# Two-layer graph network on eight cores: a new order of the stages in the last block

**Profiler page.** One profiled execution on the slowest core, in us unless ns is written; L12 is line 12 of the kernel. 1 busy time (PEld: TensorE's weight loads), 2 busy tenths in 40 slices (PEclk: granted clock), 3 DMA queues, 4 the chain that ended last, 5 costly groups with the idle time before them and its releaser, 6 DMA issues. The chain is left out here.

```text
span 359.7 us, 7388 instructions; the slowest of 8 cores (356.1 to 359.7 us)
## 1 busy us (share of the span) xinstructions
PE 301.0 (84%) x2862; PEld 199.9 (56%) x2894; DVE 285.9 (79%) x588; ACT 167.3 (47%) x296; POOL 168.4 (47%) x131
## 2 busy tenths in 40 slices
PE   7588969967596968699674766998999999999996
PEld 3444456745384565496671654556755547575664
DVE  5748789999799989969959987999577998559720
ACT  2030836646067524576004564679444746413341
POOL 4645265899743876668712130321506121726210
PEclk9585798998789989989879999999999999999999
DMA  6747403100200000400000000000000000000000
GB/s 138 229 111 185 147 2 125 61 1 2 67 3 2 0 2 0 125 4 1 2 0 1 2 3 2 0 16 5 5 1 2 16 0 17 2 24 1 9 9 15
DMA packets 8617, 11.99 MB, mean 33 GB/s; under 512 B 3771, under 2 KB 5317, under 8 KB 8582
## 3 DMA queue, kind: packets, MB, share of 16 engines
q1 hardware_dynamic: 8582, 11.51, 11.8%
HBM read 10.62 MB, written 0.52 MB: 31 GB/s over the span
## 5 line engine op out<-in xcount | busy, mean ns | idle before, releaser
L353 POOL TENSOR_TENSOR g_lo<-g,g_hi 128x1536 bf16<-128x1536 f32 x18 | 60.4, 3360 | 35.9 <-DVE g_hi L759 35.9
L554 PE MATMUL bank<-w_hi,g_hi 128*128 128x128 bf16 x288 | 57.5, 238 | 13.7 <-DVE X L780 4.6
L658 ACT ACTIVATE g<-bank,b 128x512 f32<-128x512 f32 x72 | 44.6, 688 | 29.1 <-DVE g_lo L353 16.0
L555 PE MATMUL bank<-w_lo,g_hi 128*128 128x128 bf16 x288 | 57.4, 238 | 0.0
L556 PE MATMUL bank<-w_hi,g_lo 128*128 128x128 bf16 x288 | 57.2, 238 | 0.0
L554 PEld LDWEIGHTS bank<-w_hi,g_hi 128*128 128x128 bf16 x288 | 31.2, 108 | 15.6 <-issue 15.0
L759 DVE CAST g_hi<-g 128x2048 bf16<-128x2048 f32 x18 | 28.2, 1572 | 4.6 <-PE bank L556 3.4
L555 PEld LDWEIGHTS bank<-w_lo,g_hi 128*128 128x128 bf16 x288 | 31.1, 108 | 0.4
L556 PEld LDWEIGHTS bank<-w_hi,g_lo 128*128 128x128 bf16 x288 | 31.2, 108 | 0.0
L1448 POOL TENSOR_TENSOR swbd<-em_d,rden_d 64x512 f32<-64x512 f32 x8 | 12.3, 1543 | 40.0 <-DVE rden_d L1495 40.0
L539 PE MATMUL bank<-h2lo,w_hi 128*128 128x512 bf16 x72 | 28.8, 400 | 0.7 <-issue 0.2
(11 more groups left out here) (297 smaller groups left out, 765.8 us busy)
## 6 DMA issues: line engine op xcount, KB each, us to landing
w_stage<-in_experts SPq DMA_DIRECT2D x9, 512.0 KB, 4.2
inw_stage<-in_in_wT SPq DMA_DIRECT2D x4, 584.0 KB, 4.4
wo_stage<-in_hy_outT SPq DMA_DIRECT2D x4, 256.0 KB, 3.9
X<-in_x SPq DMA_DIRECT2D x2, 256.0 KB, 3.7
out_x<-X SPq DMA_DIRECT2D x8, 64.0 KB, 1.6
adj_a<-in_adj SPq DMA_DIRECT2D x1, 256.0 KB, 4.1
g<-in_W_x SPq DMA_DIRECT2D x1, 256.0 KB
wfx<-in_W_fxT SPq DMA_DIRECT2D x1, 256.0 KB, 5.4
```

The lines of the kernel that those rows point to most:

```text
L353: return eng.tensor_tensor(m.g_lo[e % 3][:, chunks, :], m.g32[(E9 * g + e) % 2][:, chunks, :], m.g_hi[e % 3][:, chunks, :], ALU.subtract)
L554: pe.matmul(out, m.g_hi[e % 3][:, k, tok(t)], m.w_hi[:, e, d], start=(k == 0), stop=False)
L555: pe.matmul(out, m.g_hi[e % 3][:, k, tok(t)], m.w_lo[:, e, d], start=False, stop=False)
L658: act.activation(m.g32[(E9 * g + e) % 2][:, k, :], psH[k][:], ACT.Gelu, bias=m.b1[:, e * FFC + k:e * FFC + k + 1]).then_inc(c.gelu, 1)
```

**Timings so far.**

| | us |
|---|---|
| time before, median of 3 (range) | 361.43 (360.92 to 361.59) |
| the profiled execution | 361.42 |
| its span on the slowest core (all cores) | 359.7 (356.1 to 359.7) |
| TensorE busy | 301.0 (84%) |
| VectorE busy | 285.9 (79%) |
| ScalarE busy | 167.3 (47%) |
| GpSimd busy | 168.4 (47%) |

**Computes.**

```python
x = x + _L0_gnn_ref(_layernorm(x), adj, ...)      # graph attention
x = x + _L0_ffn_ref(_layernorm(x), ...)           # nine experts
x = x + _L1_gnn_ref(_layernorm(x), adj, ...)      # second graph attention
x = x + _L1_ffn_ref(_layernorm(x), ...)           # slicing layer, below
# _L1_ffn_ref, per graph of 64 nodes:
sw = softmax((xm @ W_slice.T + b_slice) / temp)                 # 8 heads x 64 slices
st = einsum('bhnc,bhng->bhgc', fx, sw) / (sw.sum(2) + 1e-5)     # slice tokens
zxbcdt = st @ in_w.T                                            # z, x, B, C, dt
xBC = silu(causal_conv3(xBC));  dA = exp(dt * -exp(A_log))
h = h * dA_t + dBx_t;  y_t = h . C_t                            # scan, forwards and backwards
y = y_fw + y_bw + x_og * (x_og @ fcD_w.T + Dp);  yg = y * silu(z)
yg = yg * rsqrt(mean(yg**2) + 1e-5) * norm_w;  ot = yg @ out_w.T
out = einsum('bhgc,bhng->bhnc', ot, sw) @ out_wT + out_b
```

**Patch.** Five strings are replaced: the lists of TensorE, ScalarE, GpSimd and VectorE are put in another order, and that of the sync queue stays as it is. Each list holds the same stages as before, and no stage's code changes.

```diff
--- before.py
+++ after.py
@@ -1023,27 +1023,25 @@
 
 
 LAST_ORDER = {
-    "tensor": """Fa-0 Fa-1 Fa-2 Fb-0 C3' C4' Fc-0 Fb-1 Fa-3 Ft-0 C6' Fc-1 Ft-1 C8' Fb-2 Ft-2 Fc-2 Fb-3 C12' Fc-3 Fa-0' DT
-        Fa-1' X-0 Ft-3 Fa-2' Fb-0' X-1 Fb-1' X-2 Ft-0' Fc-0' X-3 X-4 Ft-1' Fa-3' DA Fb-2' Sm-0 Sx-0 Fc-1' Sx-1
-        Ft-2' Sm-1 Sx-2 Sx-3 Sm-2 Fb-3' Z-0 Ft-3' Fc-2' Z-1 Sa-0 Fc-3' Z-2 Sm-3 Sa-1 Sb-0 X-0' Z-3 Sb-1 Sc-0 Sa-2
-        DT' X-1' Sc-1 Sd-0 X-2' Se-0 Sb-2 X-3' Sa-3 Sc-2 X-4' Sd-1 DA' Sg-0 Sd-2 Se-1 Sx-0' Sm-0' Sb-3 Sx-1'
-        Sx-2' Sa-0' Sm-1' Sc-3 Z-0' Sd-3 Se-2 Sg-1 Se-3 Sg-2 Sa-1' Sx-3' Sg-3 Sm-2' Sb-0' Z-1' Sa-2' Sb-1' Sc-0'
-        Z-2' Sc-1' Sd-0' Sm-3' Sa-3' Sb-2' Se-0' Sd-1' Sg-0' Sc-2' Z-3' Sb-3' Se-1' Sd-2' Sc-3' Sg-1' Se-2' Sd-3'
-        Sg-2' Se-3' Sg-3'""",
-    "scalar": """Fa-0 Fe-0 Fe-1 Fa-1 C3' Fa-2 Fc-0 Fe-2 C6' Fa-3 Ft-0 C7' Fe-3 Ft-1 Fc-1 C8' Ft-2 Fc-2 C12' Fc-3 Fa-0'
-        Fe-0' DT Fe-1' Fa-1' X-0 Ft-3 Xs-0 Fa-2' X-1 De X-2 Ft-0' Fe-2' Fc-0' Xs-1 Xs-2 X-3 X-4 Ft-1' Xs-3 DA
-        Xs-4 Fa-3' Fe-3' Sx-0 Sx-1 Ft-2' Sx-2 Sx-3 Fc-1' Ft-3' Fc-2' Z-0 Z-1 Fc-3' Z-2 X-0' Z-3 Sq-0 Sc-0 DT'
-        Xs-0' Sc-1 Sq-1 X-1' Sd-0 X-2' Se-0 Xs-1' Sc-2 Xs-2' X-3' De' X-4' Sd-1 Xs-3' DA' Xs-4' Sq-2 Sx-0' Sx-1'
-        Se-1 Sx-2' Sq-3 Sd-2 Sc-3 Sd-3 Se-2 Se-3 Z-0' Sx-3' Sq-0' Z-1' Sc-0' Sc-1' Sd-0' Z-2' Sq-1' Se-0' Sc-2'
-        Sd-1' Z-3' Sq-2' Se-1' Sq-3' Sc-3' Sd-2' Se-2' Sd-3' Se-3'""",
-    "gpsimd": """C1' Fe-0 Fe-1 Fe-2 Fe-3 C10' Fe-0' Fe-1' Pd-0 Fe-2' Fe-3' Sb-0 Pd-1 Sb-1 Pd-2 Pd-3 Sq-0 Sb-2 Sb-3 Sq-1
-        Sq-2 Sq-3 Sb-0' Pd-0' Pd-1' Pd-2' Sb-1' Pd-3' Sb-2' Sq-0' Sb-3' Sq-1' Sq-2' Sq-3'""",
-    "vector": """C0' C1' Fa-0 Wz-0 C2' C4' Fa-1 Fe-0 Wz-1 Fe-1 Fb-0 Fa-2 C5' Fc-0 Fb-1 Fa-3 C7' Fe-2 Fe-3 Fb-2 C9' Fc-1
-        C10' C11' Fc-2 Fb-3 C12' Fc-3 Fa-0' DT Fa-1' D1 Fe-0' Fe-1' X-0 Fb-0' D2 Fb-1' X-1 Fa-2' X-2 Fe-2' Fc-0'
-        D3 X-3 X-4 Fa-3' Fb-2' Sm-0 Fe-3' Sm-1 Sm-2 Fc-1' Fb-3' Fc-2' Sa-0 Fc-3' Sm-3 Sa-1 Sy-0 Sy-1 X-0' DT'
-        Sc-0 Sa-2 Sc-1 D1' X-1' X-2' Sy-2 D2' Sc-2 X-3' D3' X-4' Sg-0 Sa-3 Sm-0' Sy-3 Sm-1' Sc-3 Sa-0' Sg-1 Sg-2
-        Sg-3 Sa-1' Sy-0' Sm-2' Sy-1' Sc-0' Sa-2' Sc-1' Sm-3' Sa-3' Sy-2' Sg-0' Sc-2' Sy-3' Sc-3' Sg-1' Sg-2'
-        Sg-3'""",
+    "tensor": """Fa-0 Fa-1 Fa-2 Fb-0 C3' Fc-0 C4' Fb-1 C6' Fa-3 Ft-0 C8' Ft-1 Fb-2 Fc-1 Ft-2 Fb-3 Fc-2 Fc-3 Ft-3 C12' DT Fa-0'
+        X-0 X-1 X-2 Fa-1' X-3 Fb-0' Fa-2' X-4 Fb-1' Fc-0' Sm-0 Ft-0' Fa-3' Ft-1' Fc-1' DA Sx-0 Fb-2' Sx-1 Sx-2 Sm-1 Sx-3
+        Ft-2' Z-0 Fb-3' Sm-2 Fc-2' Ft-3' Sm-3 Fc-3' Sa-0 Z-1 Sa-1 Z-2 Sb-0 Z-3 Sa-2 Sb-1 Sc-0 DT' X-0' X-1' Sc-1 Sd-0
+        X-2' Sb-2 Sa-3 Se-0 X-3' Sc-2 Sg-0 X-4' Sd-1 Sb-3 Se-1 DA' Sd-2 Sc-3 Sx-0' Sm-0' Sg-1 Sa-0' Sx-1' Sd-3 Sa-1'
+        Se-2 Sm-1' Sx-2' Sg-2 Se-3 Sm-2' Sx-3' Sg-3 Sm-3' Z-0' Sb-0' Z-1' Sb-1' Sa-2' Sc-0' Z-2' Sc-1' Sd-0' Sa-3' Sb-2'
+        Se-0' Z-3' Sg-0' Sc-2' Sd-1' Sb-3' Se-1' Sd-2' Sc-3' Sg-1' Sd-3' Se-2' Se-3' Sg-2' Sg-3'""",
+    "scalar": """Fe-0 Fa-0 Fa-1 Fe-1 Fe-2 Fa-2 C3' Fc-0 C6' C7' Ft-0 C8' Ft-1 Fa-3 Fe-3 Fc-1 Ft-2 Fc-2 Fc-3 C12' Ft-3 DT Fe-0'
+        X-0 X-1 Xs-0 Fa-0' X-2 Fe-1' Fa-1' De Xs-1 Xs-2 X-3 Fa-2' X-4 Fc-0' Xs-3 Xs-4 Fe-2' Ft-0' Fa-3' Ft-1' DA Sx-0
+        Sx-1 Sx-2 Fe-3' Fc-1' Ft-2' Fc-2' Sx-3 Ft-3' Z-0 Z-1 Fc-3' Sq-0 Z-2 Sc-0 Z-3 DT' X-0' Sc-1 Xs-0' X-1' Sd-0 Sq-1
+        X-2' Se-0 Xs-1' De' Sc-2 Xs-2' X-3' X-4' Sd-1 Xs-3' Se-1 DA' Sq-2 Xs-4' Sc-3 Sx-0' Sq-3 Sd-2 Sx-1' Sd-3 Se-2
+        Se-3 Sx-2' Sx-3' Z-0' Z-1' Sq-0' Sc-0' Sq-1' Sc-1' Z-2' Sd-0' Se-0' Sc-2' Sd-1' Se-1' Z-3' Sq-2' Sc-3' Sd-2'
+        Sq-3' Sd-3' Se-2' Se-3'""",
+    "gpsimd": """C1' Fe-0 Fe-1 Fe-2 Fe-3 C10' Pd-0 Fe-0' Fe-1' Fe-2' Fe-3' Sb-0 Pd-1 Sb-1 Pd-2 Pd-3 Sq-0 Pd-0' Sq-1 Sb-2 Sb-3
+        Sq-2 Sq-3 Sb-0' Pd-1' Pd-2' Pd-3' Sb-1' Sq-0' Sb-2' Sq-1' Sb-3' Sq-2' Sq-3'""",
+    "vector": """Wz-0 Fa-0 C4' C0' Fa-1 C1' Fe-0 Wz-1 C2' Fa-2 Fb-0 Fe-1 C5' Fc-0 Fb-1 C7' Fa-3 Fe-2 C9' Fb-2 Fe-3 Fc-1 C10' Fb-3
+        Fc-2 C11' Fc-3 C12' DT Fa-0' D1 Fe-0' X-0 D2 X-1 Fa-1' X-2 Fe-1' Fb-0' Fa-2' X-3 X-4 Fb-1' Fc-0' D3 Fe-2' Fa-3'
+        Sm-0 Fb-2' Sm-1 Fe-3' Fc-1' Fb-3' Sm-2 Fc-2' Sa-0 Sa-1 Fc-3' Sm-3 Sy-0 Sy-1 Sc-0 DT' Sa-2 D1' X-0' D2' Sc-1 X-1'
+        X-2' Sy-2 Sa-3 Sg-0 Sc-2 D3' X-3' X-4' Sy-3 Sc-3 Sm-0' Sa-0' Sg-1 Sg-2 Sm-1' Sm-2' Sg-3 Sa-1' Sy-0' Sy-1' Sc-0'
+        Sa-2' Sc-1' Sm-3' Sy-2' Sa-3' Sc-2' Sg-0' Sy-3' Sc-3' Sg-1' Sg-2' Sg-3'""",
     "sync": """Cs DA Cs' DA' Sg-0 Sg-1 Sg-2 Sg-3 Sg-0' Sg-1' Sg-2' Sg-3'""",
 }
 
```

**After the run.** New time over old: 1.0251, so slower.

The changed kernel takes 370.73 us (370.35 to 371.19) against 361.18 us (360.10 to 361.59) in the same comparison: a ratio of 1.0251, 95% interval 1.0206 to 1.0296, 9.5 us slower. The same instructions in another order cost two and a half per cent.

The account below looks back on a forecast made before the run. VectorE was taken to set the pace before 250 us, TensorE from there almost to the end. Gate 0.8 us and idle time 1.2 us gained, 0.5 us lost in the middle: -1.5 us, so 359.9 us, likely 356.5 to 363.0.

Parts of the forecast that it names:

- every product was taken at full clock: Whole sum: TensorE stages priced at the durations shown in the rows of before, with no term for the granted clock.
- Fc-3 and with it the gate were to come 2.6 us earlier: VectorE ahead of the gate: C12' moved behind Fc-3 and waits for GpSimd and ScalarE hidden, together 2.6 us.
- The 1 us given back: Ahead of the gate: 1 us charged for Fe-3 behind Fb-2, Fb-3's weights through GpSimd and the shared banks' chain.
- Idle TensorE time before 250 us was to shrink by 1.2 us: TensorE before 250 us: drawing X-0 to X-2 forward removes some idle time, 1.2 us gained.
- The 0.5 us for the second group's first Sa: Middle, at Sa-0': six DMAs land by 305.5 with fewer products ahead to cover them; 0.5 us charged.
- The end was put at zero: End of the block: Se-3' ahead of Sg-2' hides one copy and exposes another, zero net.
- The 0.8 us that the forecast charged: TensorE behind the gate: Fa-0' after DT, less Ft-3 and C12', adds about 0.8 us.
- The strongest way to the other side: Sa-0' idles the whole difference, about 3 us, and the gate comes no earlier: 363.0 us; chance of slower 0.28.

**Why the prediction was wrong.**

The forecast was 359.9 us, 1.5 us faster, within 356.5 to 363.0 us; measured were 370.73 us, 9.5 us slower and far outside that range. In what follows the gate is the start of VectorE's Fc-3, the step that lets TensorE's dense work (DT, X, Z) begin; a spell is a stretch in which TensorE's granted clock is near 0.50 of full speed; Sm-0 is the first group's first Sm.

**The main cause.** About two thirds of the loss is TensorE's clock. The new order makes TensorE wait at new places and for longer, its granted clock falls to 0.50 behind these waits on most cores, and a good part of the low clock now falls where TensorE sets the pace. With the very same order and nothing but unused products put into TensorE's waits, the granted clock stays at 1.00 through the last block and the kernel takes 364.46 us instead of 370.73: 6.3 us come back. The other 3.3 us, over the 361.14 us of the kernel before, are the order itself at full clock. From gate to end the filled kernel takes 139.7 to 139.9 us on every core, and the two cores of the changed kernel that kept their clock there without fillers take 139.8 and 140.0 us; before it was 136.4 to 136.7 us, and on the changed kernel's slowest core 144.5 us. Nor do such products help just any order: put into the waits of the kernel before, they made it 2.1 us slower (362.21 us against 360.07).

On the slowest core the loss to the clock, read as the lag behind the filled kernel counted from the start of the block, grows in three steps: 3.8 us by the first chunk X-0 of the first group (a spell of 14 us around the gate), 1.6 us more behind Sm-0, 1.8 us more behind the second group's first Sa; 7.2 us at the end.

**The step that failed first: every product was taken at full clock.** The sum took each TensorE stage at the duration that the rows of before show, and no term stood for the clock. Those rows were of a core whose clock was 1.00 from 190 us on. Another core of the same trace shows 0.83 from 190 to 200 us and 0.66 from 210 to 220 us, so the block had low clock already; it cost next to nothing there (gate to end 136.4 us on that core too), as TensorE had idle time ahead of the gate. The Trainium skill, "TensorE: Matmul & The Clock Gate", section "HAM oscillation — how this bites in real kernels", describes waits for a DMA that put the array back to half rate, so that the work behind them starts cold. In what follows a wait this trace agrees: behind the 0.93 us for the DMAs at the second group's first Sa the products of 512 columns take 0.63 us, 0.38 us at full clock. In the length of the wait it does not: the waits of that section are about 3 to 5 us long, those that spells followed behind the gate here 0.7 to 2.0 us, and the measurement decides.

**Fc-3 and with it the gate were to come 2.6 us earlier, less 1 us for Fe-3's later place and the chain through the banks that Ft-2 and Fb-3 share.** The wait for GpSimd ahead of the normalisation (1.12 us) did go. Fc-3's wait for ScalarE did not (0.77 us before, 0.86 us after), and Fb-3, which now follows Fe-3 closely, waits for TensorE instead: 2.55 us on the slowest core. The 1 us given back was too small. At full clock (the kernel with fillers) Fc-3 begins 32.5 us after VectorE's first instruction of the block, on the slowest core before 32.8 us: a gain of 0.3 us instead of 1.6. VectorE's waits ahead of it add up to 3.7 us there against 3.4 us before (the longest are 1.18 us for ScalarE's z_c and 0.98 us at Fb-3), so of the whole gain only the 0.69 us of C12', which now comes behind Fc-3, is left, less the 0.3 us by which the waits grew. At low clock it begins at 35.0 us, a loss of 2.2 us, since the 32 products of Fb-3 take 2.00 us there instead of 1.15 and VectorE waits for them.

**Idle TensorE time before 250 us was to shrink by 1.2 us as the X chunks are drawn forward.** It moved instead. The chunks are done early, and TensorE then waits for what they lead to: 1.72 us at Sm-0 for ScalarE's last silu, where it was 0.60 us, and 0.43 + 0.21 us inside the X chunks for VectorE's taps (0.38 us in the second group), where the only such wait was 0.24 us at DA. Putting Sm-0 behind four more slicing stages only turned its wait into 2.00 us for VectorE at the first of them, Ft-0'. With the old order up to Fc-3 and the new one behind it the kernel took 366.56 us, and its cores with one spell behind the gate go from gate to end in 141.3 to 141.4 us; less the 1.4 to 1.9 us that one spell cost in the kernel with fillers ahead of the gate only, that is about the filled kernel's distance. So the price of the order at full clock lies behind the gate.

**The 0.5 us for the second group's first Sa was right as a wait and wrong as a price.** It waits 0.7 to 1.3 us for the DMAs, 0.92 us on a core that kept its clock, where the cores of before wait up to 0.53 us (0.34 us on core 1): about 0.6 us more. Behind that wait comes, on five of the eight cores, a low clock that costs 1.8 us more on the slowest. With one transposition stage moved ahead of Sa the wait was 0.25 to 0.53 us and the spell gone on all cores. With fillers everywhere but there and at Sm-0 the kernel took 366.22 us, 1.0166 times the kernel before, against 1.0097 times with all the fillers.

**The end was put at zero.** Its two main waits are 0.78 and 0.47 us, 0.69 and 0.25 us before: 0.3 us lost.

**The price at full clock, added up.** From the end of Fc-3 to the last result TensorE is idle for 5.2 us on core 1 of the changed kernel (139.10 us, 133.95 busy) and for 2.6 us before (135.80 us, 133.25 busy). So 2.6 of the 3.3 us are waits, and the ones named here make them up: 1.1 us at Sm-0, 1.0 us in the X chunks of both groups less the 0.2 us at DA, 0.4 to 0.6 us at Sa, 0.3 us at the end. The rest, 0.7 us, stands as busy time that no stage was found for. The 0.8 us that the forecast charged because Fa-0' comes after DT is not it: of Fa-0' three products more lie behind the gate (0.65 us), but the eight of Ft-3 (1.0 us) lie there no longer. All this is read from the traces and not tested one by one.

**The strongest way to the other side** was said to be the Sa wait alone, for 363.0 us (with its other terms kept the sum is 363.2 us). It named a right place, but with the clock left out it was short of the result by almost 8 us.

**What to carry to other kernels.**

Before a stage is moved, look at the granted clock of all cores, not of the slowest alone: where there are spells of low clock ahead of a gate, a new order can bring them behind the gate too, where each cost 1.4 us or more here. Price a new wait of TensorE in a full stretch as the wait plus the spell that may follow, and test it with unused products in the wait: they told the clock's share from the order's here. They are no remedy by themselves, as they cost the kernel before 2 us. Work drawn forward on one engine is only a gain if the engine that feeds its next stage keeps up.

**What was not expected of the hardware.**

At the second group's first Sa, in an otherwise full stretch, half clock began behind single waits of 0.69 to 1.27 us, and in no profile behind one of 0.53 us or less. The link is not strict. In the changed kernel, the one with the old order up to Fc-3 and the one with fillers ahead of the gate only, 19 of 24 cores lost their clock there; in the old order with fillers only one of seven cores with a wait of 0.64 to 1.12 us did. Core 5 of the changed kernel has waits of 1.72 and 0.92 us behind the gate and keeps its clock; and with the two stages moved, the 2.00 us wait at Ft-0' was followed by a spell on cores 2, 3, 4 and 6, whose clock had already been low around the gate, and by none on the other four. What decides between such cores was not settled.

With fillers in ten of its waits the kernel kept a clock of 1.00 from 190 us to the last products on every core, and the cores then agreed within 0.2 us from the start of the block to its last result (172.2 to 172.4 us), where those of the changed kernel spread from 172.9 to 179.5 us.
